# Late mixing of an adaLN and FFN kernel: one fp32 product or three fp32r products of split operands, and one or two engines that empty the banks

## The diff under test

The late planes are mixed by three fp32r products: high weights by high rows, high weights by low rows, low weights by high rows. ScalarE makes the high rows (`rows_high`, eight copies of 128x512 ahead of `copy_spread`), GpSimd the low rows (`rows_low`, eight subtractions of 128x512, four ahead of the early blocks and four behind them). In `second_blocks` VectorE splits the spread values in high and low and forms the high blocks; GpSimd forms the low ones. Every late plane has a bank of its own. For every second late plane TensorE puts the base into its bank by a product with the identity while the chain still runs (`begin_late`), and ScalarE copies the finished bank (`copy_late`); for the others VectorE adds the base as before. There are fewer transposes: they start 5 steps ahead of the chain's end (before: 20), and 10 follow it (before: 12).

```diff
@@ -65,7 +65,8 @@
 TURN_TILE, PROJECT_TILE = {10: 0, 16: 1, 24: 2}, {14: 0, 18: 1}
 CONSTANTS_AT = 6
 BY_PRODUCT = 2
-WARM_BLOCKS, WARM_STEPS, WARM_END = 18, 20, 12
+WARM_BLOCKS, WARM_STEPS, WARM_END = 18, 5, 10
+LOWS_FIRST = 4
 WARM_UP, WARM_AGAIN = 40, 6
 
 ALONE_STEPS = 81
@@ -130,11 +131,14 @@
         y_sb = over("y_sb", [P, TILES, C], F32, place)
         group_block = [P, GROUP_TILES, QUARTERS, P]
         mix_block = over("mix_block", group_block, F32, place + TILES * C * 4)
-        late_block = over("late_block", group_block, F32, place + (TILES + GROUP_TILES) * C * 4)
+        late_hi = over("late_hi", group_block, F32R, place + (TILES + GROUP_TILES) * C * 4)
+        rows_hi = over("rows_hi", [P, GROUP_PLANES, C], F32R, place + 2 * TILES * C * 4)
         w_hi, place = placed("w_hi", [P, RING, UNIT_CHUNKS, C], F32R)
         cond_rows = over("cond_rows", [P, LAST, TILES, C], F32, place)
 
         cond, place = placed("cond", [P, JOBS, TOKENS])
+        rows_lo = over("rows_lo", [P, GROUP_PLANES, C], F32R, place)
+        late_lo = over("late_lo", group_block, F32R, place + GROUP_PLANES * C * 4)
         free = place + GROUP_PLANES * C * 4 + GROUP_TILES * QUARTERS * P * 4
         by_column = [P, QUARTERS, GROUP_TILES * STREAMS]
         small = [("first_spread", [STREAMS], F32), ("first_pairs", [2], F32), ("first_own", [], F32),
@@ -142,6 +146,9 @@
         first_spread, first_pairs, first_own, spread_kern, own_kern = (
             over(name, by_column + more, dt, free + n * GROUP_TILES * STREAMS * NRES * 4)
             for n, (name, more, dt) in enumerate(small))
+        own_hi, own_lo = (
+            over(name, by_column, dt, free + n * GROUP_TILES * STREAMS * NRES * 4)
+            for n, name, dt in ((5, "own_hi", F32R), (6, "own_lo", F32)))
         cond_last = sb("cond_last", [P, TILES, C])
         wall_raw = over("wall_raw", [P, CHUNKS, NLOGIT], F32, place + 2 * TILES * C * 4)
         wb_raw = over("wb_raw", [P, STREAM_CHUNKS, C], F32, place + 3 * TILES * C * 4)
@@ -194,6 +201,7 @@
         turn_ps = [ps(f"turn_ps{i}", [P, C]) for i in range(2)]
         token_ps = [gather_ps, logit_ps]
         mix_bank = acc + [gather_ps] + turn_ps
+        late_bank = [gather_ps, acc[0], turn_ps[0], acc[1], turn_ps[1], acc[2], logit_ps, acc[3]]
 
         ids_in, rows_ready, row_of_ready = sem("ids_in"), sem("rows_ready"), sem("row_of_ready")
         w_in = [sem(f"w_in{i}") for i in range(RING)]
@@ -233,9 +241,12 @@
         kern_spread, own_step = sem("kern_spread"), sem("own_step")
         spread_copied, first_own_step = sem("spread_copied"), sem("first_own_step")
         mix_block_ready = sem("mix_block_ready")
-        late_block_ready = sem("late_block_ready")
+        late_hi_ready, late_lo_ready = sem("late_hi_ready"), sem("late_lo_ready")
+        rows_hi_ready, rows_lo_ready = sem("rows_hi_ready"), sem("rows_lo_ready")
+        own_lo_ready = sem("own_lo_ready")
         mixed = sem("mixed")
-        first_out, added_out = sem("first_out"), sem("added_out")
+        first_out = sem("first_out")
+        added_out, copied_out = sem("added_out"), sem("copied_out")
         stored = sem("stored")
 
         block = ctx.enter_context(nc.Block())
@@ -295,7 +306,10 @@
                 sp.dma_start(out[n // 2, :, :].rearrange("p (e c) -> p e c", c=C),
                              planes[:, n:n + 2, :]).then_inc(stored, 16)
             for k, n in enumerate(LATE):
-                sp.wait_ge(added_out, k + 1)
+                if k % 2 == 0:
+                    sp.wait_ge(added_out, k // 2 + 1)
+                else:
+                    sp.wait_ge(copied_out, k // 2 + 1)
                 sp.dma_start(out[n // 2, :, n % 2 * C:(n % 2 + 1) * C], planes[:, n, :]
                              ).then_inc(stored, 16)
             sp.wait_ge(stored, (GROUP_PLANES // 2 + GROUP_PLANES) * 16)
@@ -350,7 +364,16 @@
                     accum_op=ALU.add).then_inc(x_added[pair], 16)
 
             tt = nc.gpsimd.tensor_tensor
+
+            def rows_low(k):
+                pool.wait_ge(rows_hi_ready, k + 1)
+                tt(rows_lo[:, k, :], rows_of(LATE[k]), rows_hi[:, k, :].bitcast(F32),
+                   ALU.subtract).then_inc(rows_lo_ready, 1)
+
             pool.wait_ge(rows_turned, JOBS)
+            pool.wait_ge(cond_grouped, STREAMS * QUARTERS * 16)
+            for k in range(LOWS_FIRST):
+                rows_low(k)
             pool.wait_ge(spread_copied, 1)
             pool.wait_ge(masks_ready, 3)
             tt(first_spread[:], first_spread[:], same_stream[:].unsqueeze(1).unsqueeze(1)
@@ -367,6 +390,14 @@
                 for q in range(0, QUARTERS, 2):
                     block_of(tt, mix_block, t, first_own, slice(q, q + 2)
                              ).then_inc(mix_block_ready, 1)
+            for k in range(LOWS_FIRST, GROUP_PLANES):
+                rows_low(k)
+            for half in range(2):
+                pool.wait_ge(own_lo_ready, half + 1)
+                for m in range(GROUP_TILES):
+                    block_of(tt, late_lo, m, own_lo,
+                             slice(half * QUARTERS // 2, (half + 1) * QUARTERS // 2)
+                             ).then_inc(late_lo_ready, 1)
 
         @block.scalar
         def _(act):
@@ -558,6 +589,15 @@
                 act.wait_ge(mixed, n + 1)
                 nc.scalar.activation(planes[:, n, :], mix_bank[n % len(mix_bank)][:], ACT.Copy
                                      ).then_inc(first_out, 1)
+
+            def rows_high(k):
+                nc.scalar.activation(rows_hi[:, k, :], rows_of(LATE[k]), ACT.Copy
+                                     ).then_inc(rows_hi_ready, 1)
+
+            def copy_late(k):
+                act.wait_ge(mixed, GROUP_PLANES + k + 1)
+                nc.scalar.activation(planes[:, LATE[k], :], late_bank[k][:], ACT.Copy
+                                     ).then_inc(copied_out, 1)
 
             x_high(0)
             w_high(0)
@@ -631,9 +671,14 @@
             copy_y(3)
             for n in range(GROUP_PLANES, PLANES):
                 copy_base(n)
+            act.wait_ge(cond_grouped, STREAMS * QUARTERS * 16)
+            for k in range(GROUP_PLANES):
+                rows_high(k)
             copy_spread()
             for n in range(GROUP_PLANES):
                 copy_first_out(n)
+            for k in range(1, len(LATE), 2):
+                copy_late(k)
 
         @block.vector
         def _(dve):
@@ -900,20 +945,24 @@
                        same_stream[:].unsqueeze(1).unsqueeze(1).to_broadcast(
                            [P, QUARTERS // 2, GROUP_TILES * STREAMS, STREAMS]), ALU.mult
                        ).then_inc(own_step, 1)
-                    dve.wait_ge(own_step, 2 * half + 1)
+                    dve.wait_ge(own_step, 3 * half + 1)
                     reduce(own_kern[:, qs], spread_kern[:, qs], AX, ALU.add
                            ).then_inc(own_step, 1)
-                    dve.wait_ge(own_step, 2 * half + 2)
-
+                    dve.wait_ge(own_step, 3 * half + 2)
+                    scalars(own_hi[:, qs], own_kern[:, qs], 1.0, None, ALU.mult
+                            ).then_inc(own_step, 1)
+                    dve.wait_ge(own_step, 3 * half + 3)
+                    tt(own_lo[:, qs], own_kern[:, qs], own_hi[:, qs].bitcast(F32), ALU.subtract
+                       ).then_inc(own_lo_ready, 1)
                     for m in range(GROUP_TILES):
-                        block_of(tt, late_block, m, own_kern, qs
-                                 ).then_inc(late_block_ready, 1)
+                        block_of(tt, late_hi, m, own_hi[:].bitcast(F32), qs
+                                 ).then_inc(late_hi_ready, 1)
 
             def add_base(k):
                 n = LATE[k]
                 dve.wait_ge(mixed, GROUP_PLANES + k + 1)
                 dve.wait_ge(x_added[(n - GROUP_PLANES) // 2], 16)
-                tt(planes[:, n, :], mix_bank[(k + 1) % len(mix_bank)][:], planes[:, n, :], ALU.add
+                tt(planes[:, n, :], late_bank[k][:], planes[:, n, :], ALU.add
                    ).then_inc(added_out, 1)
 
 
@@ -956,7 +1005,7 @@
             while done[1] < CHAIN:
                 step(1)
             second_blocks()
-            for k in range(len(LATE)):
+            for k in range(0, len(LATE), 2):
                 add_base(k)
 
         @block.tensor
@@ -1146,13 +1195,22 @@
 
             def mix_second(k):
 
-                n, bank = LATE[k], mix_bank[(k + 1) % len(mix_bank)]
-                t, q = divmod(n - GROUP_PLANES, QUARTERS)
-                if k >= len(mix_bank):
-                    pe.wait_ge(added_out, k - len(mix_bank) + 1)
-                pe.wait_ge(late_block_ready, k // 2 + 1)
-                nc.tensor.matmul(bank[:], late_block[:, t, q, :], rows_of(n),
-                                 start=True, stop=True).then_inc(mixed, 1)
+                t, q = divmod(LATE[k] - GROUP_PLANES, QUARTERS)
```

(27 more changed lines are left out.)

## The program it belongs to

```python
cond = einsum('bsi,boi->bso', x, weight[adapter_ids])      # 512x2048 by 2048x2048 per core
xn = cond * rsqrt(mean(cond * cond, -1) + eps)
H_res  = sinkhorn_log(xn @ W_res.T + base_res)             # 4x4 per token, 50 iterations, tau 0.1
H_pre  = softmax(xn @ W_pre.T + base_pre)
H_post = softmax(xn @ W_post.T + base_post)
H_res  = (1 - g) * eye(4) + g * H_res                      # g = sigmoid(gate)
s = cond.reshape(B, T, 4, 512)
y = einsum('btnc,btn->btc', s, H_pre) @ W_branch
mixed = einsum('btij,btjc->btic', H_res, s)
out = x + (mixed + einsum('btc,btn->btnc', y, H_post)).reshape(B, T, 2048)
```

## The kernel as it stood

| | |
|---|---|
| Times, us | 289.27, 307.71, 289.58 (median 289.58) |
| The profiled execution's own time, us | 288.63 |
| Span of the profile (slowest core, 2), us | 286.8 |
| Spans of the eight cores, us | 284.0 to 286.8 |
| Granted TensorE clock, mean by core | 0.992 to 1.000 |
| PE busy, share of the span | 276.2 us, 96% |
| DVE busy | 161.0 us, 56% |
| ACT busy | 107.3 us, 37% |
| POOL busy | 43.4 us, 15% |
| Stores of the late planes (`out<-planes`, 8 of 256 KB) | 3.0 us from issue to landing (median) |
| Stores of the early planes (`out<-planes`, 4 of 512 KB) | 3.1 us from issue to landing (median) |

### Its profile

How to read it: one execution, slowest core, us unless ns; L and a number is a source line. 1 busy time by engine, 2 the same in 40 slices (tenths; PEclk the granted TensorE clock), 3 DMA queues, 4 the chain that set the end, 5 groups by cost and what they waited for, 6 DMA issues and landing times.

```text
span 286.8 us, 3796 instructions; the slowest of 8 cores (284.0 to 286.8 us)
## 1 busy us (share of the span) xinstructions
PE 276.2 (96%) x1310; PEld 216.6 (76%) x1310; DVE 161.0 (56%) x740; ACT 107.3 (37%) x192; POOL 43.4 (15%) x55
## 2 busy tenths in 40 slices
PE   7699999999999999999999999999999999999994
PEld 7588888888877888887888788888898955264661
DVE  0355755781360045332018301786999999998874
ACT  1355546380250172241057313183547602605100
POOL 4232621121112113111120000000000000323000
PEclk9889999999999999999999999999999999999999
DMA  2889998224222322232121000000970990595318
GB/s 75 223 291 294 289 310 305 81 75 137 81 75 75 125 98 73 79 141 75 73 91 55 2 0 0 0 2 1 264 178 0 224 206 15 81 183 175 150 53 240
DMA packets 9875, 35.10 MB, mean 122 GB/s; under 512 B 1664, under 2 KB 1792, under 8 KB 8960
## 3 DMA queue, kind: packets, MB, share of 16 engines
q0 software_dynamic: 5200, 18.88, 22.2%
q1 hardware_dynamic: 4656, 15.99, 20.1%
HBM read 26.47 MB, written 4.19 MB: 107 GB/s over the span
## 4 chain that ended last, share of the span: by engine, by line
PE 92%; DMA 3%; ACT 2%; DVE 1%; issue 0%; DVEq 0%
PE acc L975 57%; PE turn_ps L1065 5%; PE turn_ps L1085 4%; PE turn_ps L1095 3%; PE acc L1175 3%; DMA w_raw<-wt,first_row 2%; PE acc L1159 2%; PE acc L1197 2%; PE acc L1143 2%; PE acc L1154 2%; PE acc L1095 1%; PE acc L1105 1%; PE acc L1005 1%; DMA ids_sb<-ids 1%; PE logit_ps L1119 1%; PE logit_ps L1014 1%
## 5 line engine op out<-in xcount | busy, mean ns | idle before, releaser
L666 DVE TENSOR_TENSOR w_lo<-w_raw,w_hi 128x1024 fp32r<-128x1024 f32 x31 | 37.5, 1223 | 55.5 <-ACT w_hi L392 55.5
L975 PE MATMUL acc<-x_hi,w_hi 128*128 128x512 f32 x176 | 68.6, 390 | 0.0
L975 PE MATMUL acc<-x_hi,w_lo 128*128 128x512 f32 x176 | 68.5, 389 | 0.0
L975 PE MATMUL acc<-x_lo,w_hi 128*128 128x512 f32 x176 | 68.5, 389 | 0.0
L337 POOL DMA_INDIRECT w_raw<-wt,row_of x31 | 33.3, 1075 | 108.7 <-PE acc L975 93.4
L975 PEld LDWEIGHTS acc<-x_hi,w_hi 128*128 128x128 f32 x176 | 33.0, 188 | 7.7
L392 ACT ACTIVATE w_hi<-w_raw 128x1024 fp32r<-128x1024 f32 x31 | 32.1, 1053 | 17.8 <-DMA w_raw<-wt,row_of 17.8
L975 PEld LDWEIGHTS acc<-x_lo,w_hi 128*128 128x128 f32 x176 | 33.0, 188 | 7.1
L975 PEld LDWEIGHTS acc<-x_hi,w_lo 128*128 128x128 f32 x176 | 33.0, 188 | 6.9
L975 PE MATMUL acc<-w_hi,x_hi 128*128 128x512 f32 x64 | 25.6, 399 | 0.0
L975 PE MATMUL acc<-w_hi,x_lo 128*128 128x512 f32 x64 | 25.0, 390 | 0.0
(11 more groups left out here) (187 smaller groups left out, 370.8 us busy)
## 6 DMA issues: line engine op xcount, KB each, us to landing
x_raw<-xt SPq DMA_DIRECT2D x8, 512.0 KB, 6.1
grouped<-cond_rows SPq DMA_DIRECT2D x12, 256.0 KB, 5.9
planes<-xr SPq DMA_DIRECT2D x2, 1024.0 KB, 9.2
planes<-xr POOLq DMA_DIRECT2D x4, 512.0 KB, 7.5
out<-planes SPq DMA_DIRECT2D x4, 512.0 KB, 3.1
out<-planes SPq DMA_DIRECT2D x8, 256.0 KB, 3.0
wb_raw<-wb SPq DMA_DIRECT2D x1, 1024.0 KB, 14.1
grouped<-cond_last SPq DMA_DIRECT2D x4, 256.0 KB, 12.1
```

The lines of the kernel that those rows point to most:

```text
L666: tt(w_lo[:, slot, :, :], w_raw[:, slot, :].rearrange("p (k c) -> p k c", k=UNIT_CHUNKS), w_hi[:, slot, :, :].bitcast(F32), ALU.subtract). ...
L975: mm = nc.tensor.matmul(acc[part][:], halves[a][:, cut], whole[b], start=(chunk == 0 and m == 0), stop=(chunk == CHUNKS - 1 and m == 2))
```

## Measured

New time over old: 1.0284, so slower.

The change makes the kernel slower. Before it takes 288.72 us, after it 297.43 us (medians of 10 runs each); the ratio is 1.0284, with a 95% interval of 1.0242 to 1.0326. The profiled execution after took 296.63 us, with spans of 291.4 to 294.8 us (before: 288.63 us, and 284.0 to 286.8 us).

What follows compares the result with a forecast made beforehand. It took VectorE's serial chain, then the first late store and the DMA rate, to bound the end. Plus 0.4 us for the tail and plus 0.4 us for stalls made plus 0.8 us: 290.4 us, range 288.1 to 292.0.

Steps and rivals of the forecast that it cites:

- one or two stalls for eight subtractions: VectorE's serial chain: eight GpSimd subtractions of 128x512 should bring one or two steps of 0.61 us, not 0.19: plus 0.4 us.
- The first store: Start of the tail: two more small VectorE operations per half of block making, about 0.22 us each, delay it 0.9 us.
- GpSimd's low blocks: Block making in the tail: they run beside VectorE's block making, with no time added for them.
- Filling the DMA engines at once: Late stores in the tail: the DMA engines are filled at once, which takes 0.5 us off.
- The net: The whole tail: plus 0.9 us for the first store, less 0.5 us for the DMA engines, plus 0.4 us in sum.
- The last plane: End of the tail: with two engines on the banks its store should be issued about 1.6 us earlier.
- The rate behind the sum: Late stores: 2.1 MB at 290 GB/s take 7.2 us whatever TensorE does.
- The faster kernel of the other side: Late stores run at 380 GB/s, so the earlier last store counts: 288.2 us; no chance of its own given.
- eight late planes at 5.5 us: TensorE in the tail: fp32r products 0.23 us apart make eight planes 5.5 us, not 6.9 us, 1.4 us less.
- the end not following: End of the kernel: it follows the first store, so TensorE's 1.4 us saving should not show there.
- The base products: TensorE ahead of the chain's end: four of them fit where the transposes stood.
- ScalarE's copies, 4.25 us in all: ScalarE ahead of the spread copy: eight copies at 0.60 us fit the 5.5 us that it stood idle.

## Review

### Why the prediction was wrong

It forecast 290.4 us, 0.3% over the 289.58 us that it started from; the kernel took 297.43 us, 2.8% more than before.

**Main cause.** Eight subtractions of 128x512 on GpSimd, which make the low rows, stop the serial chains on VectorE. With the last steps of the two chains (one for each group of token tiles) as marks, group 0's chain ends 5.20 us later and group 1's another 2.64 us, 7.8 of 8.4 us. With the subtractions replaced by fills of zeros, all else of the change kept, the kernel took 289.25 us, ratio 1.0016 to before; with the subtractions and ScalarE's copies alone added to the old kernel it took 295.75 and 296.22 us.

**How it works, as far as shown.** VectorE's operations with two inputs from SBUF are held up while GpSimd subtracts, and end with the subtraction beside them; reduce and reciprocal steps keep their 0.2 us, and fills of zeros hold up nothing. With one chain left on VectorE, as beside the second four subtractions, each subtraction of 1.23 us catches one such step, which then takes 0.73 us instead of 0.19 (the first 1.30). With the chains of both groups in turn, as beside the first four, one step stayed locked out for all four subtractions, 5.40 us. With these four held until group 0's chain had ended, at a DMA share of 1.07, no step took more than 1.30 us, so it isn't the DMA traffic; that the second chain makes the difference is likely but not shown, as ScalarE's copies had nearly ended by then too and GpSimd had stood idle for 2.5 us before. The Trainium skill, in the page "SBUF — State Buffer", section "Who interferes with whom", says that "A DVE instruction with two SBUF inputs contends with a GpSimd instruction that reads SBUF", not with one that only writes it, and that `tensor_reduce` does not contend on this chip. With that rule the traces agree: 5.40, 1.30 and 0.73 us beside subtractions, 0.19 us beside fills. The same page of the Trainium skill, in the section "SBUF: two separate sides", calls the ports that the two engines share an exclusive lock, which whichever of the two instructions starts first holds for its whole length. The 5.40 us over four subtractions go beyond one instruction, and here the measurement decides.

**The step that failed.** The prediction saw that GpSimd's work could stall the chain, and it saw in the trace one step of 0.61 us. It took the 0.42 us of that one stall as the price, and one or two stalls for eight subtractions: plus 0.4 us, the lower end of that. The measured term is 7.8 us. The row was from block making, four operations of 0.6 us with inputs repeated over the block, and the four had caught one step (two on one core of the eight). A subtraction reads two full rows of 512 for 1.23 us, longer than the 0.68 us from one two-input step of a single chain to the next (three steps of 0.23 us), so none passes without catching one. An operation of 0.6 us can fall between two such steps; that block making catches only one or two steps with its four operations is seen in every trace, but whether its length is the reason was not tried.

**The tail: nearly right, in part by luck.** The first store was forecast 0.9 us later, for two more small operations in each half of VectorE's block making; it came 1.25 us later. Those operations make 0.6 us of it. The rest is block making itself: of two high blocks the first, started ahead of GpSimd's low block, keeps its 0.42 us, but the second, beside it, takes 0.84 us instead of 0.42. The prediction had let GpSimd's low blocks run beside it for nothing. Filling the DMA engines at once was to give back 0.5 us; 0.65 us came back. The net was +0.4 us forecast, +0.6 us measured (in three more profiles with the same tail +0.2 to +0.8 us). The last plane was to be ready for its store 1.6 us sooner, and was (8.7 to 8.8 us behind the chain's end on every core in place of 10.3); but SyncE issued the eight stores one behind another at 0.33 to 0.65 us each, so on the slowest cores the last one was issued only 0.95 us sooner. The rate behind the sum was too low: 290 GB/s assumed, 313 to 393 GB/s measured in the profile after, though another profile with the same tail showed 211 to 328 GB/s. The faster kernel of the other side, 288.2 us at the 380 GB/s ascribed to the early stores, had little ground: in the kernel before these moved 197 to 414 GB/s in windows of 1 us, and with fills of zeros the late stores ran at 358 to 389 GB/s and the kernel still took 289.25 us.

**TensorE: right, and beside the point.** The forecast had eight late planes at 5.5 us in place of 6.9 us, and the end not following. Products of fp32r cut two planes from 1.73 to 1.36 us (eight: 5.4 us), and the end did not follow. The base products and the later transposes fitted in front of the chain's end; ScalarE's copies, 4.25 us in all, delayed nothing, as the run with fills, which kept them, shows.

**A suspect that did nothing.** During the stall TensorE idled 4.3 us and its clock fell to 0.50, 1.2 GHz, for about 10 us. With transposes in that gap the clock stayed at 1.00 there, group 1's chain ended at the same place (30.01 us behind the fourth adding DMA in both), and the kernel took 298.99 us, no less. TensorE had slack until the chain's end. Where it idled just ahead of that end instead, as with all eight subtractions moved behind the making of the early blocks, the first part of the tail ran at 0.50 and the first store came 1.8 us later (7.37 us against 5.60 us behind the chain); transposes from 20 steps ahead of the chain's end took that back.

### What to carry to other kernels

Work isn't free because its engine is idle. Ahead of moving a two-input elementwise operation to GpSimd, ask whether VectorE runs a serial chain of two-input operations there, and price each GpSimd operation at the wait until its end, not at a stall seen beside another kind of operation. Look for stalls in the longest single operations of a group, since waits of this kind count as busy time. And when TensorE is done early and idles just before its next critical stage, that stage can run at the lower clock: here it cost 1.8 us.

### What the runs showed of the hardware

- One two-input operation of VectorE on 128x32 was locked out for 5.40 us, through four GpSimd subtractions in a row, where two chains shared VectorE (4.9 to 5.5 us on every core of three kernels); with one chain, VectorE got in at the end of each, for up to eight in a row, also with the DMA engines at a share of 1.07.
- GpSimd was not slowed in turn by much: four subtractions took 5.24 us beside the lockout and 4.93 us beside the short stalls. Beside the lockout each is recorded at 1.53 to 1.58 us and the next starts 1.24 us behind it, so that two overlap by 0.3 us; beside the short stalls it is 1.26 and 1.23 us. Whether that is the lockout's cause or its effect stays open.
- TensorE's granted clock fell to 0.50 while the engine stood idle for 4.3 us, and was back at 1.00 some 10 us after it fell.
- A block operation of VectorE on 128x256 took 0.84 us beside one of GpSimd, and 0.42 us when it started ahead of it.
- The late stores ran at 211 to 393 GB/s, all at a DMA share near 1, in profiles with the same tail.
